# Single-sample product matmuls in the last three units, and a seed matmul replaced by an addition on VectorE

**Profiler page.** How to read it: one execution, slowest core, us unless ns; L and a number is a source line. 1 busy time by engine, 2 the same in 40 slices (tenths; PEclk the granted TensorE clock), 3 DMA queues, 4 the chain that set the end, 5 groups by cost and what they waited for, 6 DMA issues and landing times.

```text
span 121.9 us, 2461 instructions; the slowest of 8 cores (120.8 to 121.9 us)
## 1 busy us (share of the span) xinstructions
PE 96.6 (79%) x891; PEld 66.3 (54%) x891; DVE 66.7 (55%) x171; ACT 57.6 (47%) x171; POOL 78.3 (64%) x107
## 2 busy tenths in 40 slices
PE   0037167999746997988996699989799999998793
PEld 0026014353532875774545575657496785886792
DVE  0489795761851266166328808828539765564031
ACT  3100231116295865663627637279366667356302
POOL 4177889888889888889888898888890000000000
PEclk9999999999996579999999999999999999999999
DMA  2951291110860611110111011111010000000000
GB/s 68 183 167 22 85 359 46 22 22 11 249 231 18 198 26 22 22 20 18 22 22 20 13 27 22 22 22 26 12 22 11 8 0 0 8 0 5 0 0 0
DMA packets 2974, 6.22 MB, mean 51 GB/s; under 512 B 1233, under 2 KB 1490, under 8 KB 2706
## 3 DMA queue, kind: packets, MB, share of 16 engines
q1 hardware_dynamic: 866, 3.60, 8.9%
q0 software_dynamic: 1664, 1.71, 7.5%
q10 hardware_dynamic: 432, 0.76, 2.2%
HBM read 6.06 MB, written 0.00 MB: 50 GB/s over the span
## 4 chain that ended last, share of the span: by engine, by line
POOL 57%; PE 23%; issue 9%; DMA 6%; DVE 2%; ACT 1%; POOLq 0%
POOL rows L349 38%; POOL spacer L356 19%; DMA rows<-table_in,idx 3%; DMA ids_sb<-ids_in 3%; PE p_z L422 2%; PE p_rt L459 2%; PE p_u L395 2%; PE p_c L410 2%; PE p_m L532 1%; PE p_c L522 1%; PE p_m L522 1%; PE p_z L522 1%; PE p_rt L445 1%; PE p_q L459 1%; PE p_u L459 1%
## 5 line engine op out<-in xcount | busy, mean ns | idle before, releaser
L349 POOL DMA_INDIRECT rows<-table_in,idx x52 | 51.0, 980 | 12.7 <-issue 9.0
L356 POOL MEMSET spacer<- 128x512 f32 x48 | 26.1, 544 | 0.1
L410 PE MATMUL p_c<-usb,wcg 128*128 128x512 f32 (+1 forms) x36 | 19.1, 625 | 2.4 <-ACT usb L760 2.4
L1072 DVE TENSOR_REDUCE cvar<-csq 128x16 f32<-128x512 f32 (+1 forms) x18 | 11.2, 625 | 15.0 <-ACT csq L775 14.7
L395 PE MATMUL p_u<-mix,rows_n 128*128 128x192 f32 (+4 forms) x66 | 11.1, 309 | 4.0 <-DVE rows_n L1063 2.6
L760 ACT ACTIVATE usb<-p_u 64x512 f32<-64x512 f32 (+1 forms) x18 | 9.8, 544 | 8.2 <-PE p_u L395 7.9
L775 ACT ACTIVATE csq<-p_c 128x512 f32<-128x512 f32 (+1 forms) x18 | 9.8, 547 | 7.8 <-PE p_c L410 7.6
L395 PEld LDWEIGHTS p_u<-mix,rows_n 128*128 128x128 f32 x66 | 9.7, 190 | 6.7 <-DVE rows_n L1063 5.3
L1080 DVE TENSOR_TENSOR tx<-p_c,crstd 128x512 f32<-128x512 f32 (+1 forms) x18 | 11.2, 625 | 3.0 <-ACT crstd L783 1.7
L422 PEld LDWEIGHTS p_z<-tx 128*64 128x64 f32 x256 | 10.1, 142 | 3.1 <-issue 1.0
L422 PE MATMUL p_z<-tx 128*64 128x68 f32 x256 | 11.6, 233 | 0.0
(11 more groups left out here) (162 smaller groups left out, 152.5 us busy)
## 6 DMA issues: line engine op xcount, KB each, us to landing
wl<-wl_in SPq DMA_DIRECT2D x1, 1280.0 KB
w<-w_in SPq DMA_DIRECT2D x1, 1280.0 KB
rows<-table_in,idx POOLq DMA_INDIRECT x52
w<-w_in SPq DMA_DIRECT2D x1, 512.0 KB
dense_pack<-dense_pack_in SPq DMA_DIRECT2D x1, 384.0 KB
rows_pack<-rows_pack_in ACTq DMA_DIRECT2D x1, 256.0 KB, 3.5
mix_pack<-mix_pack_in ACTq DMA_DIRECT2D x1, 247.0 KB
small_pack<-small_pack_in ACTq DMA_DIRECT2D x1, 238.5 KB
```

The source lines that it names most:

```text
L349: pool.indirect_dma_start(rows[:, t, h, :], None, A["table"], bass.IndirectOffsetOnAxis(ap=idx[:, n:n + 1], axis=0),).then_inc(s_landed[c] ...
L356: pool.memset(spacer[:], 0.0).then_inc(s_space, 1)
L410: pe.matmul(p_c[h][:, 0:w], wcg[:], usb[h][:, 0:w], start=True, stop=True).then_inc(s_c_in, 1)
L1072: dve.tensor_reduce(cvar[h][:, 0:size], csq[h][:, 0:size], AX.X, ALU.add).then_inc(s_cvar, 1)
```

**Timings so far.**

| | before |
|---|---|
| time, median of 3 runs | 124.19 us (124.02 to 124.39) |
| the profiled execution | 123.77 us, span 121.9 us |
| cores | 120.8 to 121.9 us |
| TensorE matmul busy | 96.6 us, 79% |
| VectorE busy | 66.7 us, 55% |
| ScalarE busy | 57.6 us, 47% |
| GpSimd busy | 78.3 us, 64% |

**Task.**

```python
# per sample: 26 gathered table rows of 64, and 256 dense features
x = layer_norm(dense @ Wd.T, gd, bd)                      # [B, 128]
y = layer_norm(einsum('bnd,ed->bne', rows, Ws), gs, bs)   # [B, 26, 128]
y = einsum('bne,pn->bep', y, Wsi)                         # [B, 128, 32]
y = layer_norm(y, gsi, bsi)
T = concatenate([x[:, None, :], swapaxes(y, 1, 2)], 1)    # [B, 33, 128]
Z = einsum('bnd,bmd->bnm', T, T)                          # [B, 33, 33]
Zflat = Z[:, TRIL_I, TRIL_J]                              # 528 values below the diagonal
z = layer_norm(Zflat @ Wl.T, gl, bl) * mask               # 384 of 512 live
h = concatenate([z, dense], axis=1)
h = maximum(h @ W_top1 + b_top1, 0)                       # 512
h = maximum(h @ W_top2 + b_top2, 0)                       # 256
return h @ W_top3                                         # [B, 1]
```

**Change tried.** From unit 6 on (`PAIRED = 6`) each sample has a matmul of its own: 32 stationary columns against its 34 columns (its 32 projections, x and ones), into one of four 32-row groups of the PSUM bank. The staged results are contiguous, so that one ScalarE copy takes the place of two, and blocks 3 and 4 have a staging tile without the pairs' second half, which halves the merge there. The x column and the ones have tiles of their own for these units. The seed matmul of the first group (`seed_first`) is gone: its first-layer matmuls start the bank themselves, and VectorE adds `hpart` to the sum in `relu1_first` ahead of the ReLU. The last group keeps its seeds.

```diff
--- before.py
+++ after.py
@@ -61,6 +61,7 @@
 BLOCKS = len(BLOCK_UNITS)
 BLOCK_SIZES = [STREAMS * (FROM[hi] - FROM[lo]) for lo, hi in BLOCK_UNITS]
 BLOCK_FROM = [STREAMS * FROM[lo] for lo, _ in BLOCK_UNITS]
+PAIRED = 6
 GROUPS = [(0, 1), (2, 3, 4)]
 LAST = len(GROUPS) - 1
 
@@ -182,13 +183,16 @@
         crstd = [sb(f"crstd{h}", [P, US]) for h in range(2)]
         tx = [sb(f"tx{i}", [P, US, 2 * TW]) for i in range(2)]
 
-        zst = sb("zst", [P, B // GS, 2, TW])
+        zst = sb("zst", [P, STREAMS * FROM[PAIRED] // GS, 2, TW])
+        tx_last = [sb(f"tx_last{i}", [P, STREAMS * US, TW]) for i in range(2)]
+        zst_last = sb("zst_last", [P, (B - STREAMS * FROM[PAIRED]) // GS, TW])
         zs = sb("zs", [P, PLACE, B])
         lst = [sb(f"lst{n}", [P, 6]) for n in range(BLOCKS)]
         lmv = [sb(f"lmv{n}", [P, 2]) for n in range(BLOCKS)]
         lsq = [sb(f"lsq{n}", [P, 1]) for n in range(BLOCKS)]
         lrs = [sb(f"lrs{n}", [P, 1]) for n in range(BLOCKS)]
         z = [sb(f"z{n}", [P, block_shape(n)[3]]) for n in range(BLOCKS)]
+        sum1 = sb("sum1", [P, H1 // P * group_samples(0)[1]])
         zT = [sb(f"zT{g}", [P, LIVE // P, group_samples(g)[1]]) for g in range(len(GROUPS))]
         hpart = sb("hpart", [P, H1 // P, B])
         h1 = [sb(f"h1_{g}", [P, H1 // P, group_samples(g)[1]]) for g in range(len(GROUPS))]
@@ -271,8 +275,8 @@
         s_zst = sem("products_staged")
         s_mrg = sem("products_merged")
         s_pl_in = sem("slots_in_psum")
-        s_zs = sem("last_slots_ready")
-        s_zsv = sem("slots_ready")
+        s_zs = sem("slots_ready_by_act")
+        s_zsv = sem("slots_ready_by_dve")
         s_o_in = sem("interaction_out_in_psum")
         s_lsq = sem("ln_mean_square_ready")
         s_var_in = sem("ln_var_in_psum")
@@ -418,15 +422,19 @@
                 size = UNIT_SIZES[k]
                 for i in range(0, size, 2):
                     at, half = i // GS * 2 * TW, i % GS // 2 * 2 * PROJ
+                    if k >= PAIRED:
+                        for a in (0, 1):
+                            sample = tx_last[k % 2][:, size * h + i + a, :]
+                            q, at = PROJ * (i % GS + a), i // GS * TW
+                            last = pe.matmul(p_z[h][q:q + PROJ, at:at + TW], sample[:, 0:PROJ], sample, start=True,
+                                             stop=True)
+                        continue
                     pair = tx[k % 2][:, (size * h + i) // 2, :]
                     last = pe.matmul(p_z[h][half:half + 2 * PROJ, at:at + 2 * TW], pair[:, 0:2 * PROJ],
                                      pair, start=True, stop=True)
                 last.then_inc(s_z_in, 1)
 
-            def place_slots(n):
-
-                first, size, _, _ = block_shape(n)
-                pe.wait_ge(s_mrg, n + 1)
+            def bank_free(n):
                 if n == 0:
                     pe.wait_ge(s_hp, 2)
                 if n == 1:
@@ -437,8 +445,18 @@
                     pe.wait_ge(s_prod, len(CHUNKS))
                 if n == 4:
                     pe.wait_ge(s_u, 2 * UNITS)
+
+            def place_slots(n):
+
+                first, size, _, _ = block_shape(n)
+                pe.wait_ge(s_mrg, n + 1)
+                bank_free(n)
+                lo = (first - BLOCK_FROM[3]) // GS
                 for b in range(GS):
-                    src = zst[:, first // GS:(first + size) // GS, b % 2, SLOTS:].rearrange("p g w -> p w g")
+                    if n < 3:
+                        src = zst[:, first // GS:(first + size) // GS, b % 2, SLOTS:].rearrange("p g w -> p w g")
+                    else:
+                        src = zst_last[:, lo:lo + size // GS, SLOTS:].rearrange("p g w -> p w g")
                     dst = out_bank[n][:, 0:PLACE * size].rearrange("p (c g b) -> p c b g", b=GS, g=size // GS)
                     for j in range(4):
                         w = min(PLACE, USED - PLACE * j)
@@ -493,14 +511,6 @@
                                          denseT[:, j, :], start=(j == 0), stop=(j == KD // P - 1), skip_group_check=True)
                 last.then_inc(s_hp_in, 1)
 
-            def seed_first():
-
-                size = group_samples(0)[1]
-                pe.wait_ge(s_zT, 2)
-                pe.wait_ge(s_hp, 2)
-                pe.matmul(p_m[:].rearrange("p (m s) -> p m s", s=size), ident,
-                          hpart[:, :, 0:size], start=True, stop=False, skip_group_check=True)
-
             def seed_last(half):
 
                 first, size = group_samples(LAST)
@@ -516,11 +526,12 @@
             def layer1(g, m):
                 if m == 0:
                     pe.wait_ge(s_zT, (2, 4)[g])
+                    pe.wait_ge(s_hp, 2)
                     if g == LAST:
                         pe.wait_ge(s_zTv, 1)
                 for j in range(ZL):
-                    last = pe.matmul(h1_at(g, m), w1[:, j, m * P:(m + 1) * P], zT[g][:, j, :], start=False,
-                                     stop=(j == ZL - 1), skip_group_check=True)
+                    last = pe.matmul(h1_at(g, m), w1[:, j, m * P:(m + 1) * P], zT[g][:, j, :],
+                                     start=(g == 0 and j == 0), stop=(j == ZL - 1), skip_group_check=True)
                 if m == 3 or g == LAST and m == 1:
                     last.then_inc(s_h1_in[g], 1)
 
@@ -677,7 +688,6 @@
             products(4, 1)
             row_gram(7)
             products(5, 0)
-            seed_first()
             transpose_rows(8)
             products(5, 1)
             layer1(0, 0)
@@ -764,6 +774,9 @@
                     act.wait_ge(s_xT, 2)
                 need(act, s_z_in, 2 * k - 2)
                 first, size = STREAMS * FROM[k], STREAMS * UNIT_SIZES[k]
+                if k >= PAIRED:
+                    act.activation(tx_last[k % 2][:, 0:size, PROJ], xT[:, first:first + size], ACT.Copy).then_inc(s_x, 1)
+                    return
                 act.activation(tx[k % 2][:, 0:size // 2, 2 * PROJ:].rearrange("p n (a w) -> p n a w", a=2)[:, :, :, 0],
                                xT[:, first:first + size].rearrange("p (n a) -> p n a", a=2), ACT.Copy).then_inc(s_x, 1)
 
@@ -786,6 +799,11 @@
                 size = UNIT_SIZES[k]
                 lo = (STREAMS * FROM[k] + size * h) // GS
                 act.wait_ge(s_z_in, 2 * k + h + 1)
+                if k >= PAIRED:
+                    lo -= STREAMS * FROM[PAIRED] // GS
+                    act.activation(zst_last[:, lo:lo + size // GS, :].rearrange("p g w -> p (g w)"),
+                                   p_z[h][:, 0:size // GS * TW], ACT.Copy).then_inc(s_zst, 1)
+                    return
                 src = p_z[h][:, 0:size // 2 * TW].rearrange("p (g w) -> p g w", w=2 * TW)
                 act.activation(zst[:, lo:lo + size // GS, :, 0:PROJ],
                                src[:, :, 0:2 * PROJ].rearrange("p g (a w) -> p g a w", a=2), ACT.Copy)
@@ -1077,6 +1095,12 @@
                 need(dve, s_z_in, n - 3)
                 size = UNIT_SIZES[k]
                 half = size // 2
+                if k >= PAIRED:
+                    dve.tensor_tensor(tx_last[k % 2][:, size * h:size * h + size, 0:PROJ],
+                                      p_c[h][:, 0:size * PROJ].rearrange("p (s c) -> p s c", c=PROJ),
+                                      crstd[h][:, 0:size].unsqueeze(2).to_broadcast([P, size, PROJ]),
+                                      ALU.mult).then_inc(s_t, 1)
+                    return
                 dve.tensor_tensor(tx[k % 2][:, half * h:half * h + half, 0:2 * PROJ].rearrange("p n (a w) -> p n a w", a=2),
                                   p_c[h][:, 0:size * PROJ].rearrange("p (n a w) -> p n a w", a=2, w=PROJ),
                                   crstd[h][:, 0:size].rearrange("p (n a) -> p n a", a=2).unsqueeze(3).to_broadcast(
@@ -1085,13 +1109,18 @@
             def merge(n):
 
                 first, size, _, _ = block_shape(n)
-                groups = zst[:, first // GS:(first + size) // GS, :, :].rearrange("p g a w -> p (g a) w")
+                if n < 3:
+                    groups = zst[:, first // GS:(first + size) // GS, :, :].rearrange("p g a w -> p (g a) w")
+                    width = 2 * size // GS
+                else:
+                    lo, width = (first - BLOCK_FROM[3]) // GS, size // GS
+                    groups = zst_last[:, lo:lo + width, :]
                 dve.wait_ge(s_zst, 2 * BLOCK_UNITS[n][1])
                 if n == 0:
                     dve.wait_ge(s_wlin, 16 * N_WL)
                 dve.memset(carrier[:, n:n + 1], 0.0)
                 dve.copy_predicated(groups[:, :, SLOTS:PROJ],
-                                    lower[:].unsqueeze(1).to_broadcast([P, 2 * size // GS, SLOTS]),
+                                    lower[:].unsqueeze(1).to_broadcast([P, width, SLOTS]),
                                     groups[:, :, 0:SLOTS]).then_inc(s_mrg, 1)
 
             def copy_slots(n):
@@ -1120,9 +1149,11 @@
                 last.then_inc(s_zTv, 1)
 
```

(7 more changed lines are left out.)

**Forecast.** The prediction took TensorE to bound the kernel where the change acts. It counted 0 for ScalarE and VectorE savings, seed removal and addition, and near 0 for the singles, giving 124.15 us, no change beyond 0.3%, range 123.5 to 124.8 us.

**After the run.** Slower: a run takes 1.0% more time than it did.

| | before | after |
|---|---|---|
| time, median | 123.81 us (20 runs, 123.15 to 124.39) | 125.78 us (20 runs, 123.93 to 128.96) |
| ratio | | 1.0100, 95% interval 1.0075 to 1.0126 |
| the profiled execution | 123.77 us, slowest span 121.9 us | 125.60 us, slowest span 123.0 us |
| cores of it | 120.8 to 121.9 us | 120.2 to 123.0 us |
| TensorE matmul busy | 96.6 us | 97.0 us |

The change made the kernel slower by 1.0%.

A forecast was written before the change was run, and what follows sets the result against it.

The forecast's parts named there:

- TensorE sets the end from 94 us on, and the savings on ScalarE and VectorE are worth nothing: From 94 to 112 us the chain of waits is almost only TensorE; savings on ScalarE and VectorE count 0.
- Removing the seed matmul is worth 0, as it stood ahead of a wait: The 1.13 us matmul at 85.52 us preceded 0.63 us idle awaiting a gather; without it TensorE only waits longer: 0.
- The addition on VectorE fits into a gap of 1.65 us: Between slot copy (108.42 us) and statistics (110.07 us), addition and wait take about 0.75 us, 0.2 us to spare: 0.
- The singles cost between 0.6 us more and 0.4 us less, near 0: TensorE's 64 samples: 128 single passes replace 2.20 us of pairs; middle of the two estimates taken, near 0.
- the slot placement: TensorE row used as nearest stand-in for singles: 32 passes, mostly 40 columns, 0.71 us, 22 ns each; gives 2.8 us.
- The cheap end of the forecast's sum: Contiguous singles with overlapping column groups, as in the interaction's passes, at 14 to 17 ns: 0.4 to 0.1 us less.
- The strongest way to the slower side: Singles pay the placement's 22 ns and VectorE's addition overruns its gap by 0.2 us: 124.9 us; chance of slower 0.27.

**Why the prediction was wrong.**

It forecast 124.15 us and no change, with 124.8 us at most; the kernel took 125.78 us.

**The main cause: TensorE's clock fell, because the seed matmul had kept TensorE busy ahead of a wait.** The matmul took 1.13 us and stood before a wait for a gather of at most 0.93 us (0.63 on the slowest core). Without it, TensorE was idle there for 1.05 to 2.09 us on seven of the profiled execution's cores (0.62 us on one). On one to three of the 8 cores in each profiled execution without it, the granted clock fell from 1.00 to 0.50 for a time between about 86 and 92 us, and 22 of 25 executions of the kernel after had a core whose mean clock shows such a fall. On such a core the stretch behind the wait took 8.35 us, against 6.71 us on a core of the same execution whose clock held. Three kernels show that this is the cause. With only the seed's removal made, the clock fell as well, and the kernel took 1.0044 of before's time (1.0010 to 1.0077), again 1.0060 (1.0016 to 1.0104). With only the singles made, no record shows a fall there, and the kernel took 0.9994 (0.9972 to 1.0015). With the whole change and an unread matmul of the same size in the seed's old place, none does either, and the kernel took 0.9968 (0.9939 to 0.9997); its slowest span averaged 121.97 us, against 123.25 us for the kernel after and 122.00 for before. The same unread matmul behind the wait didn't hold the clock in at least 2 of 4 executions. (Its time, 1.0116 of before's, holds about 1.0 us that the matmul itself costs in that place.)

The Trainium skill, "TensorE: Matmul & The Clock Gate", section "HAM oscillation — how this bites in real kernels", describes the same sequence: a wait for a DMA lets the gate throttle, and the work behind it starts cold. The waits of its example are 3 to 5 us long. The traces agree on the sequence but not on the length, with a clock of 0.50 behind a wait of 1.61 us. "Part 1: The HAM clock gate" of the same page of the Trainium skill says that what the gate watches runs freely and doesn't start with the kernel. That fits what was seen here, namely that a core with a 1.99 us wait kept its clock while a core of the same execution with 1.61 us lost it; no run here shows the phase itself.

**The second cause: a fetch of instructions at the very end.** The kernel after's last 16 KB fetch of instructions starts 1.7 us behind the last recorded instruction, and its time stood 2.43 us above the slowest core's span on average, against 1.82 us in before. With two tiny matmuls more at the beginning of TensorE's program, the last fetch started 5.4 us ahead of the end and the excess was 1.75 to 1.91 us again; the kernel took 1.0031 (0.9998 to 1.0064) of before's time. (Its mean time is 1.21 us below the kernel after's, half of it outside the span and half a shorter span.) No kernel whose last fetch lies ahead of the end has an excess over 1.91 us in any execution: neither that one, nor those with only the singles, only the seed's removal, or the unread matmul in either place. It took the singles to bring an eighth fetch about, and the loss of the seed matmul's instructions to move it behind the end. What in the fetch the execution waits for, no record shows. That the queue of these fetches serves TensorE isn't named in the record; it is concluded from the fetches moving when only TensorE's program grew.

The slowest core's span averaged 123.25 us against 122.00 us, and what lies outside it 2.43 us against 1.82 us: 1.25 + 0.61 = 1.86 us, and the mean times are 125.68 and 123.81 us (the rest is rounding). That sum holds whatever the causes are. That the first part is the clock's is shown by the cores that kept theirs (mean 0.971 or more): they span 120.8 us on average in the kernel after and 121.0 us in before, and the slowed ones of the kernel after 122.9 us.

The steps, one by one:

- *TensorE sets the end from 94 us on, and the savings on ScalarE and VectorE are worth nothing.* Right. The stretch up to the second top layer shrank by 0.15 us, and TensorE's own rows give that.
- *Removing the seed matmul is worth 0, as it stood ahead of a wait.* This is the step that failed. Its direct worth was indeed near 0 (cores that kept their clock without it span 121.1 us, against 121.0 us with it), but the sum took the clock behind the wait for given, and what was taken away was part of what held it. The removal cost the kernel 0.4 to 0.6% by itself, and by the mean times, 124.82 and 123.81 us, 0.8%.
- *The addition on VectorE fits into a gap of 1.65 us.* Right. It took 0.68 us and the ReLU behind it 0.43 us, and 0.58 us of the gap were left.
- *The singles cost between 0.6 us more and 0.4 us less, near 0.* It came out on the cheap side: 1.82 us for 128 passes of 34 columns, 14 ns each, where the slot placement's passes of width 32 take 22 ns. (The cheap end of the forecast's sum was also slightly off: at 17 ns, 128 passes are 2.18 us, 0.02 us less than the pairs and not 0.1.) The placement was a poor stand-in; its operands are strided and the singles' are not, but whether that is the reason wasn't tried. In the time, the saving of 0.15 us couldn't be told from nothing.
- *What stands outside the span stays.* The prediction never said this and counted on it. It was worth 0.6 us.
- *The strongest way to the slower side* was named as slow singles and an overrun on VectorE, 124.9 us. Neither happened, and neither the clock nor the fetch was among the ways named.

What stays open: whether a smaller matmul in the gap would hold the clock too, which wasn't tried, whether the kernel after has more slowed cores than the one that only lacks the seed (1.6 against 1.2 per execution) by chance, and why a mean of 2.43 us outside the span comes with a scatter of 1.8 to 3.2 us.

**What to carry to other kernels.**

Before taking work off TensorE that "costs nothing" because a wait follows it, add up the idle time that it leaves and look whether the granted clock still holds behind it, on all cores; on a chip-wide kernel, one core of eight is enough to lose. Here a useless matmul in that gap was worth more than a shorter program. Behind it the same matmul cost about 1.0 us and didn't keep every core's clock. And compare the time of an execution with its span: where the difference changes from one kernel to the next, look at when the last instructions are fetched.

**What the runs showed of the hardware that was not expected.**

- A granted clock of 0.50 followed an idle wait of 1.6 us on TensorE on one core and not one of 2.0 us on another in the same execution; the cost was 1.6 us. A third core, busy for 1.24 of the 3 us from 84 to 87 where the slowed one was busy for 1.39, kept its clock too.
- The same 1.12 us matmul ahead of the wait held the clock of all cores, in 11 executions; behind it a core was slowed in 2 of 4. Without it, at least one core had a mean clock of 0.958 or 0.959 in 22 of 25 executions of the kernel after and in 18 of 24 with only the seed removed; in 61 of the kernel before none had.
- Single matmuls of 32 stationary columns against 34 contiguous moving ones, written in turn to four 32-row groups, took 14 ns a pass. The placement's, of 24 to 40 strided columns and the same width, took 22 ns.
- A kernel whose last 16 KB fetch of instructions starts behind its last instruction took 0.6 us more on average outside the span. The Trainium skill, "Runtime: NRT & Kernel Launch", section "Instruction fetch mechanics", says that instructions come in blocks of 16 KiB and that the cost of crossing into the next is mostly hidden. The traces agree on the size, and the chain of waits names none of the fetches inside the span; the one behind its end differs, as it goes with 0.6 us.
